# Weights of a causal attention loaded once per group of four heads instead of once per batch

## The edit

SyncE loads each weight buffer once per group and no longer once per batch. `wo[0]` and `wo[1]` are loaded in the first batch. `wv` for the next group is loaded behind the reciprocals of head 3 of the third batch, `wts[0]` behind those of head 0 and `wts[1]` behind those of head 2 of the fourth batch. TensorE waits once per group for each, with counts that go by the group.

```diff
@@ -468,25 +468,26 @@
             load_wv(0)
             load_wo(1, 0)
             with sp.Fori(0, PAIRS // 2) as group:
+                now, new = sp.snap(group + 0), sp.snap(group + 1) & 3
+
                 for r in range(B):
                     it = B * group + r
-                    now = sp.snap(group + 0)
-                    u = now if r < B - 1 else sp.snap(group + 1) & 3
-
                     for h in range(SLOT):
                         reciprocals(SLOT * it + h, h % 2)
-                        if h == 0:
+                        if (r, h) == (0, 0):
                             load_wo(0, now)
-                            load_w(0, u)
-                            load_wv(u)
-                        elif h == 1:
+                        elif (r, h) == (0, 1):
                             load_wo(1, now)
-                        elif h == 2:
-                            load_w(1, u)
+                        elif (r, h) == (2, 3):
+                            load_wv(new)
+                        elif (r, h) == (3, 0):
+                            load_w(0, new)
+                        elif (r, h) == (3, 2):
+                            load_w(1, new)
             for p in range(2):
-                sp.wait_ge(w_in[p], 16 * (ITERS + 1))
-                sp.wait_ge(wo_in[p], 16 * (ITERS + p))
-            sp.wait_ge(wv_in, 32 * (ITERS + 1))
+                sp.wait_ge(w_in[p], 16 * (PAIRS // 2 + 1))
+                sp.wait_ge(wo_in[p], 16 * (PAIRS // 2 + p))
+            sp.wait_ge(wv_in, 32 * (PAIRS // 2 + 1))
             sp.wait_ge(rb_in, 16 * (HEADS + 1))
 
         @block.tensor
@@ -589,12 +590,12 @@
                                 pe.wait_ge(qf_ready, 2 * n + 3)
                             elif u == 2:
                                 pe.wait_ge(qf_ready, 2 * n + 4)
-                                if h == 0:
-                                    pe.wait_ge(w_in[1], 16 * it + 16)
-                                elif h == 1:
-                                    pe.wait_ge(wv_in, 32 * it + 64)
-                                elif h == 2:
-                                    pe.wait_ge(w_in[0], 16 * it + 32)
+                                if (r, h) == (0, 0):
+                                    pe.wait_ge(w_in[1], 16 * group + 16)
+                                elif (r, h) == (B - 1, 1):
+                                    pe.wait_ge(wv_in, 32 * group + 64)
+                                elif (r, h) == (B - 1, 2):
+                                    pe.wait_ge(w_in[0], 16 * group + 32)
                             elif e == 0:
                                 pe.wait_ge(kl_ready, 4 * g + 6)
                             else:
@@ -643,7 +644,10 @@
                                 turn(n, u, 0)
                                 if has_product(h, u):
                                     if e == 0:
-                                        pe.wait_ge(wo_in[1 - h // 2], 16 * it + 16)
+                                        if r == 0:
+                                            pe.wait_ge(wo_in[1 - h // 2], 16 * group + 16)
+                                        elif (r, h) == (1, 0):
+                                            pe.wait_ge(wo_in[1], 16 * group + 32)
                                         pe.wait_ge(ot_ready, n + 3)
                                     pe.wait_ge(out_taken, 2 * n + 3 - e)
                                     product(po, e, 1 - h // 2)
@@ -652,7 +656,6 @@
             pe.wait_ge(pl_ready, NPARTS * HEADS + NPARTS)
             pe.wait_ge(out_taken, 2 * HEADS + 1)
             outputs((2, 4), SLOT - 1, 1)
-            pe.wait_ge(wo_in[1], 16 * ITERS + 16)
             pe.wait_ge(ot_ready, HEADS + 3)
             pe.wait_ge(out_taken, 2 * HEADS + 2)
             product(po, 0, 1)
```

## What the kernel has to compute

```python
w = qkv * (3.0 * x * h * n) ** (-0.25)
q, k, v = jnp.einsum('bsx,xAnh->Abnsh', input, w)
q = q + q_bias[:, None, :]
a = jnp.einsum('bnqh,bnkh->bnqk', q, k) * h ** (-0.5)
...
a = a + relative_causal(pos_scores)
mask = jnp.tril(jnp.ones((s, s), dtype=bool))
a = jax.nn.softmax(jnp.where(mask, a, NEG_INF), axis=-1)
o = jnp.einsum('bnqk,bnkh->bqnh', a, v).reshape(b, s, n * h)
...
out = o @ (out_kernel * (fan_in * fan_out) ** (-0.25)) + out_bias
```

## Baseline

| | |
|---|---|
| median of 3 runs | 2577.47 us (2576.36 to 2590.7) |
| profiled execution, its own time | 2579.61 us |
| its span | 2577.8 us |
| mean granted TensorE clock | 0.931 |
| TensorE busy | 2216.7 us, 86% |
| VectorE busy | 1779.1 us, 69% |
| ScalarE busy | 1660.0 us, 64% |
| GpSimd busy | 1013.5 us, 39% |
| loads of `wts`, issues and size | 34, 384 KB |
| loads of `wv`, issues and size | 34, 128 KB |
| loads of `wo`, issues and size | 33, 64 KB |

### Its profile

One profiled execution on the slowest core, in us unless ns is written; L12 is line 12 of the kernel. 1 busy time (PEld: TensorE's weight loads), 2 busy tenths in 40 slices (PEclk: granted clock), 3 DMA queues, 4 the chain that ended last, 5 costly groups with the idle time before them and its releaser, 6 DMA issues. The chain is left out here.

```text
span 2577.8 us, 47808 instructions
## 1 busy us (share of the span) xinstructions
PE 2216.7 (86%) x16033; PEld 1821.8 (71%) x16033; DVE 1779.1 (69%) x3023; ACT 1660.0 (64%) x4087; POOL 1013.5 (39%) x702
## 2 busy tenths in 40 slices
PE   5799898899889989988989984789888878988877
PEld 2588897788788878877978871567665456766634
DVE  4666676576666667665766765777876568787755
ACT  2566676576666667665766761687886348888832
POOL 3434444343344435334434433344443124444420
PEclk9899999999999999998999996898999889899989
DMA  4101101011111111111111012110110001111100
GB/s 159 29 21 26 31 21 32 21 30 23 26 31 22 32 21 26 27 26 32 21 22 31 21 32 89 24 27 20 28 24 21 0 13 26 23 24 24 24 9 33
DMA packets 113822, 75.38 MB, mean 29 GB/s; under 512 B 72579, under 2 KB 96557, under 8 KB 113077
## 3 DMA queue, kind: packets, MB, share of 16 engines
q1 hardware_dynamic: 113652, 73.24, 11.9%
HBM read 48.32 MB, written 6.55 MB: 21 GB/s over the span
## 5 line engine op out<-in xcount | busy, mean ns | idle before, releaser
L785 DVE TENSOR_TENSOR plA<-turned,phA 128x512 fp32r<-128x512 f32 (+3 forms) x512 | 285.5, 583 | 254.5 <-ACT phA L695 253.0
L843 POOL TENSOR_TENSOR qh<-qf,zero 128x512 fp32r<-128x512 f32 x130 | 135.1, 1039 | 792.5 <-DVE qf L745 772.2
L681 ACT ACTIVATE p32A<-scA,nm 128x896 f32<-128x896 f32 (+3 forms) x257 | 245.8, 956 | 257.9 <-DVE nm L772 255.2
L772 DVE TENSOR_REDUCE nm<-scA 128x1 f32<-128x896 f32 (+3 forms) x257 | 261.2, 1017 | 167.5 <-PE scA L525 147.6
L695 ACT ACTIVATE phA<-turned 128x512 fp32r<-128x512 f32 (+3 forms) x512 | 251.5, 517 | 87.1 <-PE turned L537 87.0
L1334 POOL TENSOR_TENSOR pb_l<-pb_l,rs_l 128x512 f32<-128x512 f32 x128 | 157.3, 1229 | 375.3 <-DVE rs_l L1282 375.3
L537 PE MATMUL turned<-ident,p32A 128*128 128x128 f32 x1664 | 244.8, 276 | 0.0
L1164 ACT ACTIVATE pb_l<-s_ps_l,nm_l,r_l 128x128 f32<-128x128 f32 x512 | 226.9, 459 | 0.0
L549 PE MATMUL po<-phA,vhl 128*128 128x256 f32 (+1 forms) x902 | 220.2, 282 | 0.0
L550 PE MATMUL po<-plA,vhl 128*128 128x256 f32 (+1 forms) x902 | 212.8, 282 | 0.0
L496 PE MATMUL scA<-kh,qh 128*128 128x512 f32 (+3 forms) x514 | 199.1, 387 | 11.7 <-ACT p32A L681 11.7
(11 more groups left out here) (216 smaller groups left out, 6522.7 us busy)
## 6 DMA issues: line engine op xcount, KB each, us to landing
vs_l<-v_l SPq DMA_DIRECT2D x140, 128.0 KB, 2.2
rb<-denominators SPq DMA_DIRECT2D x64, 256.0 KB, 4.2
wts<-split_weights SPq DMA_DIRECT2D x34, 384.0 KB, 4.7
wv<-split_weights SPq DMA_DIRECT2D x34, 128.0 KB, 4.0
split_weights<-whl SPq DMA_DIRECT2D x2, 2048.0 KB, 7.0
wo<-in_wo_dram SPq DMA_DIRECT2D x33, 64.0 KB, 3.8
X<-in_xT_dram SPq DMA_DIRECT2D x1, 2048.0 KB
tab_of<-in_rot_dram SPq DMA_DIRECT2D x2, 1024.0 KB
```

What stands on the lines that cost most here:

```text
L681: act.activation(p32[s][u % 2][:, 0:w], sc[s][:, 0:w], ACT.Exp, bias=nm[:, s, u % 2:u % 2 + 1], accum_out=den[:, e, t:t + 1]).then_inc(exp ...
L772: dve.tensor_reduce(nm[:, s, u % 2:u % 2 + 1], sc[s][:, 0:w], AX.X, ALU.max, negate=True).then_inc(mx_ready[s], 1)
L785: dve.tensor_tensor(half_block(pl, t, j0, j1), src, half_block(ph, t, j0, j1).bitcast(F32), ALU.subtract).then_inc(pl_ready, 1)
```

## Measured

The kernel now needs 5.8% less time.

| | before | after |
|---|---|---|
| median of 4 runs | 2579.39 us | 2432.32 us |
| lowest to highest | 2576.36 to 2590.7 | 2431.29 to 2433.89 |
| ratio to before, 95% interval | | 0.9423, 0.9393 to 0.9452 |
| profiled execution, its own time | 2579.61 us | 2433.89 us |
| its span | 2577.8 us | 2432.1 us |

The kernel is 147.1 us faster, 5.8%. The medians of before and after come from one set of runs, made together.

The account below looks back on a forecast made before the run. The prediction took TensorE to bound the attention stage: 2577.5 us less 110.5 of waits for the value weights and 38 of low clock gave 2429. It put 2432 us, range 2418 to 2466.

Parts of the forecast that it names:

- TensorE alone bounds the stage: Attention stage, about 100 to 1545 us: TensorE bounds it, busy 82.94 of 90 us, against VectorE 62.73 and ScalarE 60.96.
- The wait is made by the order of the loads: Attention passes: wv, issued behind head 0's reciprocals, comes late; 16 waits of 6.9 us, 110.5 us in all, go.
- Why it is late: Head 0 of a pass: wv is issued behind the reciprocals at 303.8 us, its data there at 308 us.
- The slack of the new load, 13 us: Head 3 of the third batch: wv issued 20 us earlier, formerly about 7 us late, is some 13 us early.
- The loads of `wts`, which were to keep their slack: Attention: loads of wts[0] and wts[1] keep about a head of time before their first reader; their waits cost nothing.
- The clock, 38 us: Behind each wv wait: 4.76 us at half clock cost 2.4 us; 16 times that, 38 us, should go.
- The idle time lowers the clock: Behind each wv wait: without TensorE's idle 305 to 308 us, the half clock's 2.4 us should go too.
- Little is given back; the turns of the groups stay: Attention stage: VectorE and ScalarE keep 20% slack at an 81 us pass; the few waits at group turns stay.
- The way to the other side, less clock for a TensorE without pauses: Attention stage: clock lower by 0.11 over 1300 us gives back 148 us, about 2580 us; chances within 1% 0.03, slower 0.02.

## Review

### Why the prediction was right

The kernel went from 2579.4 to 2432.3 us; 2432 was forecast, from 2418 to 2466. That it was hit within a microsecond is in part luck: the sum of the terms was 2429 us, the few us added to it were not worked out, and the forecast started from 2577.5 us. The main cause is that TensorE, which bounds the attention, no longer stands idle for the value weights once per pass over a batch: 16 waits, 110.5 us in total, are gone, and with them the half clock behind each, 37.7 us by TensorE's busy time for the same matmuls.

- **TensorE alone bounds the stage.** Right. The profile before had it busy 82.94 of 90 us, with one kind of wait; after, it is busy 270.00 of the 270 us between 780 and 1050 at a clock of 1.00. With 416 matmuls added, 96 us at 0.23 us each, the kernel after the change took 2544.6 us; that is 93 us more than a kernel without the waits in the same set (the kernel before with `wv` loaded one head earlier in every batch).
- **The wait is made by the order of the loads.** Right, and the number of loads plays next to no part in it. With the load for every batch kept and only issued one head earlier, the kernel fell from 2616 to 2452 us. With one load per group put back to the late place, four waits of 8.2 us returned and the time was 2488 us. So it is the place of the load that gives the gain, and the same place serves as well with a load for every batch. The fewer transfers by themselves were worth about 2 us of TensorE's idle time in one comparison and at most some 5 us in another.
- **Why it is late.** The prediction named only the issue behind the reciprocals. The trace shows what stands there: the write of the reciprocals is issued at 291.44 us and the next transfer, their read back, at 301.94, so 10.5 us pass for 4 KB. The weights come behind the read back. SyncE's queue in the kernel before, and its waits in the whole stage (us, times, longest):

```profile
291.44 0.35 SPq L461 DMA_DIRECT2D denominators<-rcp  x1
301.94 0.45 SPq L464 DMA_DIRECT2D rb<-denominators  x1
```

```profile
SPq L464 <- DMA denominators<-rcp: 573.1, 62, 10.6
```

Issuing the weights in between, ahead of SyncE's wait, left 16 waits of 4.1 us, where they were 6.9 us in the kernel before (2536 us, against 2442 for the change in the same set), because the weights then arrived 12 us after their issue. The place behind the round trip of an earlier head has neither fault, and there the change puts the load.

- **The slack of the new load, 13 us.** Right: issued at 344.5 us, asked for at 363.4, with 3.0 to 5.2 us to land. The loads of `wts`, which were to keep their slack, cost no wait either.
- **The clock, 38 us.** Right in size: TensorE's busy time for the same 8765 matmuls of the stage fell by 37.7 us. The term was read from one pass, 2.4 us, and taken 16 times. That pass happened to be an average one: the 16 passes lost from 1.4 to 3.1 us, 37.2 us in all. The Trainium skill, "TensorE: Matmul & The Clock Gate", section "Terms", puts the penalty at the throttled time times (1 - K/N), thus half of it at half clock. The trace agrees: half of the time at half clock behind the 16 waits is 37.2 us, and 37.7 were measured in busy time.
- **The idle time lowers the clock.** Right as far as it was tested. The kernel before, with 26 extra matmuls on TensorE ahead of each wait, had the same bursts of weights and 2.7 us of idle time in each pass, where a late load costs 8.2 us of wait in that set. Its clock stayed full in 5 of 16 passes, and 19.6 us of the loss remained. It took 2603.6 us against 2615.7 us, 12 us less and not 38, for the fill was too short to end the idle time and, with the wait that was left, longer than the wait it replaced. With the load early for every batch the bursts stay too, and the clock was 1.00 from 780 to 1050 us. How long TensorE may be idle before the clock falls is not shown: it fell behind 1.9 us in one pass and stayed full behind 3.1 us in another.
- **Little is given back; the turns of the groups stay.** Right: four waits for ScalarE and three for which the profile shows no cause, 11.7 and 5.8 us before, 11.6 and 5.1 after.
- **The way to the other side, less clock for a TensorE without pauses.** It did not come: the stage's mean clock rose from 0.95 to 0.99.

One small term was not foreseen: the stage became 150 us shorter and the span 146. The cause of these 4 us is open.

### What to carry to other kernels

Look at the one wait of the busiest engine that comes once per pass, and at what is issued ahead of its transfer: a load that waits in program order behind another chain's round trip is as late as that chain, however small and quick the load. Move it behind the previous round trip. Saving its bytes did next to nothing by itself here (2 to 5 us, where the change gave 147), and issuing it straight behind a write of scattered elements won only part. Count a wait of several microseconds on TensorE at more than its length: here 6.9 us of idle time cost 2.4 us more of half clock behind it, and waits of 4.1 us cost nearly as much, 2.1 us each (34.1 us in 16). So a wait that is shortened and not ended keeps most of its clock loss.

### What the runs showed of the hardware

- A write of 4 KB in single elements of 4 bytes held SyncE for 10.5 us in the kernel before (291.44 to 301.94 us); over its 64 heads it was 8.4 to 11.1 us, 9.5 in the median. In the stretches from 293 to 301 us the DMA engines show no traffic, so most of the time went by after the data had moved, until its completion was seen. Elsewhere the same round trip took 8.5 us (373.28 to 381.82, after), 11.6 us (286.59 to 298.14) and 12.0 us (292.27 to 304.27, with the matmuls ahead of the wait). The Trainium skill, "DMA: Bandwidth & Descriptors", section "Rules for kernel authors", says that a strided last dimension is lowered to one descriptor per element; the trace agrees: 1,040 of the 1,041 packets between 291 and 301 us are under 512 bytes.
- Transfers issued right behind such a write crawl: the two loads of `wv` took 12 us there, while the DMA engines were mostly 5 to 35% busy.
- The clock followed TensorE's idle time, but not by its length alone: with the waits cut to 1.7 to 3.7 us by extra matmuls, it fell to half behind 11 of 16.
- The kernel before differs between the three sets (2579, 2601 and 2616 us) more than the kernel after does between two of them (2432 and 2442). In the set of 2616 us, whose kernel before has no trace, the same round trip took 11.0 to 11.4 us in the median of its four kernels, where it took 9.5 us before and 9.9 us after in the set of the result; and the wait for the late load was 8.2 us and not 6.9. Over 16 passes that would be 21 of the 36 us (an estimate). A kernel that stands in a round trip carries the round trip's length into its time.
